# Fused attention and quantized linear layer on eight cores: in four of eight chunks the matmuls of projections and of P·V run as pairs on 64 rows

## What was changed

In chunks 2, 3, 6 and 7 no matmul uses 128 rows. A fill group is done twice over 64 rows: its upper half (rows 0 to 63) in one bank beside the lower half (rows 64 to 127) of the group ahead of it in the other bank; both halves accumulate in the same bank one after the other, and the lower half waits for the semaphore of its upper half. P·V of a unit is done as two sides: one side has head 0 on rows 0 to 63 beside head 1 on rows 64 to 127, the other side the reverse, and each gap holds one side of the units that are ready. A change of side waits for the last P·V before it. The planner makes a gap after each unit rather than after each half pair of units, and puts the first P·V of a pair of heads after the scores and rows. In chunk 7, O takes both banks for a pair of heads.

```diff
+EMPTYING = 900.0
...
+HALVES = (2, 3, 6, 7)
...
-def pv_total(su):
+def o_place(su, hp):
     g, q0, nq = SUBS[su]
-    return (4 * (g % 4) + q0) * nq + nq * (nq + 1) // 2
-
-
-def o_place(su, hp):
-
-
-    nq = SUBS[su][2]
-    if nq == 4:
+    if nq == 4 or g in HALVES:
         return 2048, 512, False
     return 2048 + ((su * 8 + hp) % 2) * 512, nq * 65, True
...
+    def row(self, more=True):
+        if self.at_row == 0 and more and self.upper is None:
+            if self.forced is not None:
+                self.main.remove(self.forced)
+                group, self.forced = self.forced, None
+            else:
+                group = self.take()
+            if group is not None:
+                n = 0 if self.lower is None or self.lower[1] else 1
+                if self.lower is None:
+                    n = min((0, 1), key=lambda k: self.bank_time[k])
+                self.bank_before[group] = self.bank_free[n]
+                self.upper = (group, n)
+        if self.upper is None and self.lower is None:
+            return 0.0
+        self.pe.append(("row", self.upper, self.lower, self.at_row))
+        self.now += 220.0
+        self.at_row += 1
+        if self.at_row == 8:
+            if self.lower is not None:
+                group, n = self.lower
+                self.filled(group, n)
+                self.bank_free[n] = group
+                self.bank_time[n] = self.now
+            self.upper, self.lower, self.at_row = None, self.upper, 0
+        self.spend(0.0)
+        return 220.0
+    def bank_rests(self):
+        if self.at_row or self.lower is None:
+            return False
+        return self.now < self.bank_time[1 - self.lower[1]] + EMPTYING
+    def rows(self, budget):
+        self.debt += budget
+        while self.debt > 110.0 and not self.bank_rests():
+            ns = self.row()
+            if ns == 0.0:
+                self.debt = 0.0
+                break
+            self.debt -= ns
+    def drain(self):
+        while self.upper is not None or self.lower is not None:
+            self.row(more=False)
...
     def force(self, group):
+        if self.halves:
+            if group in self.main:
+                self.main.remove(group)
+                self.main.insert(0, group)
+                self.forced = group
+            while self.forced is not None or any(
+                    c is not None and c[0] == group
+                    for c in (self.upper, self.lower)):
+                self.row()
+            return
...
+    def pv_parts(self, u):
+        if u not in self.pv_todo:
+            self.pv_todo[u] = [(m, side) for m in (0, 1) if pv_blocks(u)[m]
+                               for side in (0, 1)]
+        return self.pv_todo[u]
+    def pv_left(self, su, hp):
+        return sum(len(pv_blocks(u)[m]) for u in OF_PAIR[su, hp]
+                   for m, _ in self.pv_parts(u))
+    def pv_item(self, u, masked, side):
         su, hp, kd = UNITS[u]
+        g = SUBS[su][0]
+        todo = self.pv_parts(u)
+        for one in ((0, 1) if side is None else (side,)):
+            todo.remove((masked, one))
+        first = (su, hp) not in self.pv_done
+        self.pv_done.setdefault((su, hp), u)
         blocks = pv_blocks(u)[masked]
-        if not blocks:
-            return
-        g = SUBS[su][0]
-        n0 = self.pv_done.get((su, hp), 0)
-        total = pv_total(su)
-        self.pv_done[su, hp] = n0 + len(blocks)
         for k, _, _ in blocks:
             self.force(("v", (g // 4) * 4 + k // 4, k % 4, hp // 4))
-        self.pe.append(("pv", u, masked, n0, last))
-        left = total - self.pv_done[su, hp]
+        left = self.pv_left(su, hp)
+        self.pe.append(("pv", u, masked, side, first, not todo, left == 0))
         if left == 0:
             self.hold = 0.0
             self.o_out(su, hp)
-        elif left <= 4:
+        elif left <= 8:
             self.hold = self.now + 2000.0
-        self.spend(60.0 * len(blocks))
+        self.spend((60.0 if side is None else 34.0) * len(blocks))
+    def pv(self, u, masked):
+        if (masked, 0) in self.pv_parts(u):
+            self.pv_item(u, masked, None)
+    def pv_side(self, u):
+        self.side = 1 - self.side
+        some = [(w, m) for w in range(max(0, u - 8), u - 1)
+                for m, side in self.pv_parts(w)
+                if side == self.side and w + m <= u - 2
+                and (not self.begins(w) or self.ended(w))]
+        for w, m in some:
+            self.pv_item(w, m, self.side)
+    def begins(self, u):
+        return UNITS[u][:2] not in self.pv_done
+    def ended(self, u):
+        i = UNITS[u][0] * 8 + UNITS[u][1]
+        return i == 0 or not self.pv_left((i - 1) // 8, (i - 1) % 8)
...
+    def halves_of(self, g, pairs):
+        while self.open is not None:
+            self.step()
+        self.halves, self.side = True, 0
+        units = [u for p in pairs for u in (2 * p, 2 * p + 1)]
+        for k, u in enumerate(units):
+            first = u >= 3 and self.begins(u - 3)
+            second = u >= 4 and UNITS[u - 4][:2] != UNITS[u - 5][:2]
+            if not (first or second):
+                self.pv_side(u)
+            self.scores(u)
+            if second:
+                self.pv_side(u)
+            ns = self.left() / (len(units) - k)
+            if g == NCH - 1:
+                ns = min(ns, 1200.0)
+            if len(units) - k > 4:
+                self.rows(ns)
+            else:
+                self.debt = 0.0
+                for _ in range(4):
+                    self.row(more=False)
+            if first:
+                self.pv_side(u)
+        self.drain()
+        self.halves = False
+        for u in range(units[-1] - 4, units[-1] - 1):
+            self.pv_rest(u)
+    def pv_rest(self, u):
+        for m, side in list(self.pv_parts(u)):
+            self.pv_item(u, m, side)
...
+            if g in HALVES:
+                self.halves_of(g, pairs[g])
+                continue
             for p in pairs[g]:
...
+            def product(group, bank, kk, p0, p1, start, stop):
+                if group[0] in ("q", "k"):
+                    _, g, i = group
+                    W = WQ if group[0] == "q" else WK
+                    LHS, l0 = W, kk * 1024 + i * 128
+                    RHS, r0 = xt_of(g), kk * 512
+                elif group[0] == "v":
+                    _, g, r, dc = group
+                    LHS, l0 = xt_of(g), kk * 512 + r * 128
+                    RHS, r0 = WV, kk * 1024 + dc * 512
+                elif group[0] == "wo":
+                    _, n, dc = group
+                    g, r = n // 4, n % 4
+                    LHS, l0 = QO, ((g * 8 + kk) % 16) * 512 + r * 128
+                    RHS, r0 = WO, kk * 1024 + dc * 512
+                else:
+                    _, n, dc = group
+                    LHS, l0 = QT8, (n % 2) * 1024 + kk * 128
+                    RHS, r0 = W8, kk * 1024 + dc * 512
+                return eng.matmul(bank_of(bank), LHS[p0:p1, l0:l0 + 128],
+                                  RHS[p0:p1, r0:r0 + 512], start=start,
+                                  stop=stop, skip_group_check=True)
+            def fill(group, bank, p):
+                if p == 0:
+                    wait_group(group)
                 for kk in (2 * p, 2 * p + 1):
-                    mm = eng.matmul(bank_of(bank), lhs[kk], rhs[kk],
-                                    start=(kk == 0), stop=(kk == 7),
-                                    skip_group_check=True)
+                    mm = product(group, bank, kk, 0, 128, kk == 0, kk == 7)
                 if p == 3:
                     mm.then_inc(fill_sem, 1)
+            sides, upper_at = [None], {}
+            def row(upper, lower, kk):
+                if upper is not None:
+                    if kk == 0:
+                        wait_group(upper[0])
+                    mm = product(*upper, kk, 0, 64, kk == 0, False)
+                    if kk == 7:
+                        mm.then_inc(upper_sem, 1)
+                    if kk == 7:
+                        upper_at[upper[0]] = len(upper_at) + 1
+                if lower is not None:
+                    if kk == 0:
+                        t.wait_ge(upper_sem, upper_at[lower[0]])
+                    mm = product(*lower, kk, 64, 128, False, kk == 7)
+                    if kk == 7:
+                        mm.then_inc(fill_sem, 1)
...
+            def pv(u, masked, side, first, last, final):
                 su, hp, kd = UNITS[u]
                 g = SUBS[su][0]
                 b = g // 4
                 blocks = pv_blocks(u)[masked]
                 i = su * 8 + hp
-                if n0 == 0 and i:
+                o_at, o_head, one = o_place(su, hp)
+                k = pv_at[u, masked, side]
+                if side is not None and side != sides[0]:
+                    t.wait_ge(pv_sem, k - 1)
+                sides[0] = side
+                if first and i:
                     back = 1
```

(122 more changed lines are left out.)

## What the kernel has to compute

```
h = 16; Q, K, V = split_heads(x @ WQ.T), split_heads(x @ WK.T), split_heads(x @ WV.T)   # x: 16 x 2048 x 1024
scores = einsum('bhqd,bhkd->bhqk', Q, K) / sqrt(64), causal
attn   = softmax(scores)
x = layernorm(x + merge_heads(attn @ V) @ WO.T)
xn = x * rsqrt(mean(x*x) + 1e-6)
xq = clip(round(xn * s), -128, 127) / s,  s = 127 / max|xn|     # per token
x = layernorm(x + xq @ (w_int8 * weight_scale).T + bias)
```

## The kernel as it stood

| | |
|---|---|
| measured, median of 3 | 974.26 us (973.99 to 975.16) |
| profiled execution | 973.92 us, span of the slowest core 972.4 us |
| busy, share of the span | PE 95%, ScalarE 70%, VectorE 55%, GpSimd 23% |
| L817 fills, L871 P·V, L837 scores: PE on the chain that ended last | 47%, 16%, 15% of the span |
| exponential of 128x1024 (L927) | 1112 ns each |
| stretch 670 to 790 us (chunk 6) | PE busy 117.03, ScalarE 90.72 us |
| stretch 790 to 925 us (chunk 7) | PE busy 130.73, ScalarE 121.52 us |
| granted TensorE clock | 1.00 up to 880 us, 0.97 in the last stretch |

### One profiled run, no edit

How to read it: one execution, slowest core, us unless ns; L and a number is a source line. 1 busy time by engine, 2 the same in 40 slices (tenths; PEclk the granted TensorE clock), 3 DMA queues, 4 the chain that set the end, 5 groups by cost and what they waited for, 6 DMA issues and landing times.

```text
span 972.4 us, 23999 instructions; the slowest of 8 cores (969.8 to 972.4 us)
## 1 busy us (share of the span) xinstructions
PE 919.7 (95%) x8713; PEld 418.9 (43%) x8713; DVE 534.5 (55%) x1292; ACT 677.5 (70%) x701; POOL 225.1 (23%) x297
## 2 busy tenths in 40 slices
PE   2999999999999989999999999999999999999986
PEld 1444444444444434333444444444444444445542
DVE  0111188636884247653138737863587525777884
ACT  0146666777777699899744566676787779988951
POOL 5024322321212121211122322232121211122220
PEclk9999999999999999999999999999999999999998
DMA  9999441420143041221144241142323210123221
GB/s 120 151 181 208 56 66 34 132 75 12 30 112 94 15 55 44 72 61 50 36 63 66 77 142 23 34 135 72 50 34 104 66 50 12 33 50 101 85 59 67
DMA packets 99698, 71.28 MB, mean 73 GB/s; under 512 B 70656, under 2 KB 89088, under 8 KB 99584
## 3 DMA queue, kind: packets, MB, share of 16 engines
q1 hardware_dynamic: 78768, 50.88, 20.3%
q0 software_dynamic: 20816, 18.88, 14.6%
HBM read 55.05 MB, written 16.78 MB: 74 GB/s over the span
## 4 chain that ended last, share of the span: by engine, by line
PE 78%; DVE 5%; DMA 5%; ACT 4%; issue 3%; DVEq 2%; POOL 1%; POOLq 0%; SPq 0%; ACTq 0%
PE ps L817 47%; PE ps L871 16%; PE ps L837 15%; DMA WV<-wvt 4%; ACT PT L927 4%; DVE OS L996 2%; DMA QT<-QB 1%; DVEq L1056 1%; DVE SM L1057 1%; DVE SM L992 0%; DVE Z L968 0%; DVE Z L976 0%; DVE SM L1066 0%; POOL WK L1119 0%; POOL WQ L1119 0%
## 5 line engine op out<-in xcount | busy, mean ns | idle before, releaser
L927 ACT ACTIVATE PT<-ps,SM 128x1024 bf16<-128x1024 f32 (+2 forms) x576 | 588.7, 1065 | 153.8 <-PE ps L837 151.7
L1166 POOL TENSOR_TENSOR PT<-PT,MASK 128x256 bf16<-128x256 bf16 (+1 forms) x192 | 159.1, 836 | 495.5 <-ACT PT L927 495.3
L871 PE MATMUL ps<-VX,PT 128*128 128x65 bf16 x4352 | 233.3, 194 | 11.6 <-DVE OS L996 10.9
L871 PEld LDWEIGHTS ps<-VX,PT 128*128 128x128 bf16 x4352 | 178.1, 97 | 153.1 <-issue 110.1
L837 PE MATMUL ps<-QO,KT 64*128 64x512 bf16 (+2 forms) x1744 | 191.8, 300 | 7.6 <-ACT PT L927 5.8
L817 PE MATMUL ps<-XT,WK 128*128 128x512 bf16 x512 | 128.8, 382 | 17.3 <-DMA XT<-xt 17.3
L817 PE MATMUL ps<-W,QT 128*128 128x512 bf16 x512 | 135.7, 382 | 4.8 <-DMA QT<-QB 3.8
L817 PE MATMUL ps<-WO,QO 128*128 128x512 bf16 x512 | 135.5, 378 | 3.5 <-issue 2.5
L837 PEld LDWEIGHTS ps<-QO,KT 64*128 64x128 bf16 x1744 | 59.2, 94 | 181.9 <-issue 176.9
L817 PE MATMUL ps<-XT,WQ 128*128 128x512 bf16 x512 | 129.8, 380 | 0.0
L817 PE MATMUL ps<-WV,XT 128*128 128x512 bf16 x512 | 126.0, 378 | 0.9 <-DMA WV<-wvt 0.9
(11 more groups left out here) (55 smaller groups left out, 584.3 us busy)
## 6 DMA issues: line engine op xcount, KB each, us to landing
Z<-x SPq DMA_DIRECT2D x32, 512.0 KB, 4.2
y<-Z SPq DMA_DIRECT2D x31, 512.0 KB, 2.7
XT<-xt POOLq DMA_DIRECT2D x7, 1024.0 KB, 11.7
WK<-wkt POOLq DMA_DIRECT2D x4, 512.0 KB, 20.8
WQ<-wqt POOLq DMA_DIRECT2D x4, 512.0 KB, 24.1
WV<-wvt POOLq DMA_DIRECT2D x2, 1024.0 KB, 40.7
WO<-wot POOLq DMA_DIRECT2D x1, 2048.0 KB, 68.8
W<-w8t POOLq DMA_DIRECT2D x1, 2048.0 KB, 81.7
```

What stands on the lines that cost most here:

```text
L871: mm = eng.matmul(ps[:, o0:o0 + 65], PT[:, p0:p0 + 128], VX[:, v0:v0 + 65], start=(n0 + j == 0 and not (one and s_)), stop=(n0 + j == tota ...
L927: eng.activation(dst, src, AF.Exp, bias=EB, scale=0.125).then_inc(exp_sem, 1)
L1166: eng.tensor_tensor(blk, blk, msk, ALU.mult).then_inc(mask_sem, 1)
```

## On the chip

Slower: a run takes 6.2% more time than it did.

The changed kernel takes 1034.91 us against 974.71 us for the kernel before beside it, 1.0616 times as long (95% interval 1.0601 to 1.0631). The range of the prediction was missed on the far side.

A forecast was written before the change was run, and what follows sets the result against it. TensorE was taken to bound chunks 2 and 6, nearly level with ScalarE in 3 and 7. Savings of 11 + 3 + 2 = 16 us, taken down to 12, gave 962 us, range 947 to 986.

The forecast's parts named there:

- Two switches of 0.10 and 0.09 us a unit are removed: Chunk 3 unit: entering 128-row work and returning to 64 rows cost about 0.19 us a unit, on the path, removed.
- P·V in pairs may cost 54 ns a pair: If two weight loads run one after another: 13 us more in each of chunks 2 and 6, about 988 us; slower 0.28.
- The handover of a group from its upper to its lower half costs 0.05 to 0.1 us: Semaphore between halves of each fill group, some 150 groups: 8 to 14 us, part hidden between gaps.
- The sum: Savings of 11 + 3 + 2 = 16 us, taken down to 12 for handovers and waits on the normalization.
- Chunks 2 and 6 gain 5 to 6 us each: 44 x 0.19 = 8 us per chunk, less 2 to 3 us for handovers; ScalarE's 90 us does not bind.
- In chunks 3 and 7 ScalarE's exponential of 1.11 us leaves only 2 to 4 us: Chunk 3 could give 23 us, but the exponential lasts as long as the unit; chunk 7 alike, less single-buffered O's cost.

## Looking back

### Why the prediction was wrong

The forecast was 962 us, 12 less than before; the kernel took 1034.9, 60.2 more. The main cause is the fills (the projections and the quantized layer) in pairs of halves. With everything else of the change kept and the fills put back on 128 rows the kernel took 991.3 us instead of 1034.9, so 43 us are theirs.

A group of eight 128-row matmuls needs one PSUM bank. As an upper half beside the lower half of the group ahead, two groups are open at all times and hold both fill banks, so the next group needs the very bank that was filled last. Each group's end is then a handover that something has to wait for: the bank has to be emptied (evacuated) first. In the changed kernel the plan rests 900 ns at each group's end for that and then issues eight rows in one piece. At six of the seven changes from one pair of heads to the next in chunk 2, and at all seven in chunk 6, no fill is left between the last P·V of one and the first of the other; before there were four products at each.

Three things follow from the rests. The first was taken away in a run of its own, the other two are read from the traces:

- *Bare waits for the normalization.* Without fills nothing is left to do between the last P·V of one pair of heads and the first of the next: six waits of up to 2.7 us in chunk 2, 12.5 us, where the kernel before had four, 1.7 us in all. With the wait taken away (the normalization reads a constant) the kernel fell by 22.5 us, the kernel before by only 3.8 with the same edit. With the fills on 128 rows and evenly spread these waits were zero in chunk 2 although nothing of the normalization or of P·V was changed.
- *The clock.* Behind three of those six waits, and three in chunk 6, the granted clock fell to half, from 2.4 to 1.2 GHz, for 3.4 us each; the engine had just stood idle for 2.2 to 2.8 us. At half speed 3.4 us of work lose 1.7 us, so six of them cost about 10 us by this estimate, part of the 22.5. Without the waits no dip was left in the two chunks.
- *Uneven gaps.* In chunk 3 the plan of before puts two products into 112 of 120 gaps; the changed one puts none into 33 and five or six into 25. ScalarE starves behind the full gaps, and TensorE waits for exponentials in the empty ones (9.4 us, 1.0 before). The idle time of the exponential behind the scores went from 9.8 to 18.3 us in chunk 3, and five groups of work slid there from chunk 2.

Taking the rests out does not save it. With evacuations reading a constant too, and neither a rest nor a wait for an evacuated bank left, the changed kernel took 990.1 us against 967.1 for the kernel before with the same constants. Handovers that fell inside a run of fills, 94 of 150 in the plan, now showed a bare stop of about 0.42 us, TensorE waiting for its own last matmul; in all 93 halves on the slowest core started over 0.35 us after the one before instead of 0.11, 44 us together. With the halves in separate banks, so that none waited, the kernel fell by 36.9 us to 953.1, 14 us below the kernel before with the same constants. The Trainium skill, page "TensorEngine Tiling (Array Packing)", section "Gotcha 1: PSUM Pressure", states why the halves have to be kept in order at all: different row tiles can't access the same PSUM bank at the same time, and software has to see to that. No run here let two row groups write one bank together, so that rule itself is not tested; what these runs price is the order, at 0.42 us each time that it is bare.

Put together as steps between kernels with like edits: 18.7 us for the waits for the normalization and the dips behind them, 18.5 us for rests and evacuation waits ((1012.4 − 990.1) − (970.9 − 967.1)), 36.9 us for handovers, −14.0 us for the pairs themselves, 60 us in sum. The split depends on the order in which things were taken off: in the changed kernel rests stand where the bare handovers would be, and the two are forms of one cost.

The steps of the prediction, one by one:

1. *Two switches of 0.10 and 0.09 us a unit are removed.* Right. In an uninterrupted stretch of chunk 3 a unit took 0.89 us for the work of 1.11, so 0.22 us went. The same page of the Trainium skill states in its section "Key Properties" that changing the tiling mode drains TensorE. The traces fit it: about 0.1 us at each change between 64 and 128 rows and none between 64-row pairs.
2. *P·V in pairs may cost 54 ns a pair, the strongest way to be slower.* Its size was unknown and came out small: sixteen 64-row matmuls of 65 columns in 0.24 us, 30 ns a pair, less than the 32 ns of one on 128 rows. The kernel is slower, but not this way. (The working of that rival also slipped: 0.17 us for each of 88 units is 15 us a chunk, not 13.)
3. *The handover of a group from its upper to its lower half costs 0.05 to 0.1 us, 8 to 14 us in all, partly hidden.* This is the step that failed. Only the wait of the lower half for its upper half was priced, and too low: 0.42 us where it is bare, four to eight times as much. The emptying of the bank stands nowhere in the sum: the constant of 900 ns in the diff and the rule that no row may go before it were in plain sight, and eight rows (1.7 us) of work then need a rest of 0.9 us with only scores and P·V to fill it. Together with what they uncovered the fills in halves cost 43 us. The sum had set aside 2 to 3 us in each of chunks 2 and 6, and 4 us more for handovers and waits on the normalization.
4. *Chunks 2 and 6 gain 5 to 6 us each, since nothing else binds there.* They lost 16.3 and 20.7. I took the waits of before as given and did not ask what covered the normalization: the fills between two pairs of heads did, and the change takes them away. With all handovers, evacuation and normalization waits gone, these chunks did reach 120.1 and 116.7 us, 6.1 and 5.4 below the kernel before with the same edits. So the gain itself was sized well; what it was set against was not.
5. *In chunks 3 and 7 ScalarE's exponential of 1.11 us leaves only 2 to 4 us.* The premise was wrong, though the outcome hides it. The 1112 ns of the table are one instruction's own length, and successive ones overlap: with handovers and waits gone ten of them went by in 10.38 us and scores followed each other after 1.00 us; chunk 3 fell to 129.9 us against 135.4 for the kernel before with the same constants. Before, it was TensorE that set the 1.11. Chunk 7 shows no gain even so, 145.2 against 137.4 us; up to 6.8 us of that are stretches at half the granted clock.

### What to carry to other kernels

Halving a matmul over two row groups makes its accumulation two passes over one bank, and whoever pairs a group with its successor keeps two banks open instead of one: count banks and handovers before counting switches, and price a wait of TensorE for its own result as a stop of its own (0.42 us here). Pairing pays where each half has a bank of its own (953 against 967 us here, with the sum left out), as two heads' scores have. And whatever fills gaps also covers other waits: before moving it, ask which wait ends last in the gap that becomes empty.

### What the runs showed of the hardware that I had not expected

- A wait of TensorE for its own just issued matmul, through a semaphore, stopped it for 0.42 us at 512 columns, four times the cost of changing between 64 and 128 rows (0.10 to 0.11 us).
- Two 64-row matmuls with 65 columns, each with its own weight load, went by in 30 ns together, as fast as one on 128 rows with one load (32 ns).
- Exponentials of 128x1024 last 1.11 us each by the profile but can start 1.00 us apart.
- In the changed kernel six waits of 2.2 to 2.8 us were followed within 1.5 us by 3.4 us at half the clock, but another of 2.2 us and several of 1.4 to 2.0 us in the same chunks were not. The length of a stop does not decide it alone: with the halves in separate banks the clock fell to half for 10.2 us in chunk 3, and in the 11 us before that no stop of TensorE was longer than 0.72 us.
